# Scores of the even and the odd heads in one step on PE, 64x64 tiles interleaved, both masks ahead

## The chip, the cores and the metric

One Trainium2 chip. The same program runs on its 8 cores, each with 2 of the 16 sequences of 256 tokens. The time is in device microseconds (us), that of the slowest core. All times below are us unless marked ns.

## What is computed

The input is normalised (layer norm without weights), then goes through two branches. One is a decoder-like attention with a causal mask and a tanh. The other is two layers of local attention (8 heads of 64, windows of 64 tokens, each window sees itself and the one before) and a gated FFN. The answer is `x + s * silu(f)`, with `s` and `f` the two branches. What the change touches is the local attention's score:

```python
bq = q.reshape(b, h, w, WINDOW, d) * QK_SCALE          # q, k: l2-normalised, scaled, rotated
bk, bv = (look_around(bk), look_around(bv))            # the window before, and the window
sim = jnp.einsum('bhwid,bhwjd->bhwij', bq, bk)
mask = (i < j) | (i > j + WINDOW) | (j == -1)
sim = jnp.where(mask, -jnp.finfo(sim.dtype).max, sim)
attn = jax.nn.softmax(sim, axis=-1)
out = jnp.einsum('bhwij,bhwjd->bhwid', attn, bv)
```

## The kernel before

The work is cut into tiles of 128 tokens: 4 tiles a core and layer, 8 in all. Every step of the attention and of the FFN runs once for each of these; they are called item 0 to item 7 here, and tile n of the FFN follows item n of the attention. Even items are the first half of a sequence, odd items the second, whose first window also sees the last window of the tile before.

Each engine has a list of steps. Their order is written out by hand in the table `ORDER` (L47 to L134): a number for each step and item, over all engines together; `in_order` sorts an engine's steps by it, and the engine runs them strictly one after the other. Engines wait for each other by semaphores that count up, so a step whose input is late holds up all that stands behind it on its engine. PSUM has 8 banks with fixed uses. `S_EVEN` and `S_ODD` hold the scores of four heads each, [128 tokens x 4 x 128 keys], and later the transposed probabilities of the same heads.

The steps that matter, in the order in which an item goes through them:
- `scores_even`, `scores_odd` on PE (`scores`, L971 to L1003): a bf16 mask matmul over the whole bank (L984), then for each of 4 heads two fp32 products, for the two windows of the tile. A head's 64 channels are rows 0 to 63 (even) or 64 to 127 (odd) of `qT` and `kT`; a window's 64 tokens are the column half of the array. So even heads use the upper row half, odd heads the lower one, and each head's two products use the two column halves. L992 and L994 are these products in even items, L998 and L1001 in odd items. Each fp32 product is two matmul instructions in the trace.
- `max_even`, `max_odd` on DVE (L765), behind the semaphore `s_ready`.
- `exps_even`, `exps_odd` on ACT (L577): four exponentials each.
- `inverse_sums`, `norm_even` and `norm_odd` on DVE (L773, L779).
- `p_transpose_even`, `p_transpose_odd` on PE (L1008), into the banks of the scores.
- `p_copy_even`, `p_copy_odd` on ACT (L586): the transposed probabilities to SBUF, which sets a bank free; they count `pT_copied` up.
- `apply_values` on PE (L1026 to L1029), `o_copy` on ACT (L593), `output` on PE (L1038), `x_add` on DVE (L790).
- The FFN: `shift` (PE L1056), statistics on DVE (L798 to L689), `rstd` on POOL (L428), `ffn_norm` (DVE L692), `norm_transpose` (PE L1072), `norm_copy` (ACT L601), three parts of `up` (PE L1090), `gelu` (ACT L613) and `hidden` (DVE L818), `down` (PE L1099), `ffn_add` (DVE L827). ACT loads a table whenever it goes from exponentials to gelu or back.

A bank is free for the scores of item n when the probabilities of item n − 1 were copied out of it. So the even head waits for `p_copy_even` of the item before, the odd head for `p_copy_odd`:

```python
if n:
    pe.wait_ge(pT_copied, 2 * n - 1 + e)
```

Of the kernel before, what the change touches and what calls it, by code (L numbers as in the profile page):

```python
# [47 lines left out]
    "keep_busy": [1, 2, 3, 4, 5, 7, 9, 11, 15, 18, 20, 39, 41, 61, 82, 93],  # L48
    "x_transpose": [17, 30, 70, 91, 244, 301, 351, 413],
    "k_project": [24, 53, 78, 143, 249, 322, 370, 439],  # L50
    "q_project": [32, 67, 105, 127, 254, 314, 363, 427],
    "dec_tokens": [36, 114],
    "dec_query": [43, 101],
    "v_project": [46, 64, 121, 213, 296, 356, 414, 476],
    "dec_scores": [58, 130],
    "dec_transpose": [73, 162],
    "q_transpose": [90, 124, 171, 218, 303, 366, 425, 470],
    "dec_context": [95, 173],
    "k_transpose": [98, 139, 187, 245, 323, 380, 433, 487],
    "scores_even": [110, 149, 193, 258, 337, 391, 448, 497],  # L60
    "scores_odd": [117, 155, 199, 283, 345, 410, 452, 500],
    "p_transpose_even": [134, 179, 216, 306, 377, 436, 474, 520],
    "p_transpose_odd": [147, 190, 219, 317, 390, 443, 477, 524],
    "apply_values": [164, 208, 267, 324, 400, 456, 491, 530],
    "output": [175, 228, 280, 352, 420, 467, 505, 541],
    "shift": [186, 239, 291, 361, 431, 498, 522, 549],
    "norm_transpose": [198, 257, 310, 375, 451, 519, 534, 565],
    "up": [204, 206, 226, 265, 272, 276, 319, 332, 335, 383, 388, 398, 461, 482, 484, 526, 528, 538, 551, 555, 561,
        570, 573, 575],
    "down": [235, 293, 342, 407, 508, 546, 567, 585],  # L70
    "keep_busy_late": [553, 559, 579, 582],
    "exp_table": [0, 21, 33, 83, 111, 347, 501],
    "round_weights": [14, 22, 27, 80, 85, 233],
    "token_shift": [19, 34, 72, 97, 246, 304, 355, 418],
    "k_square": [29, 57, 99, 150, 255, 328, 376, 446],
    "dxw_copy": [40, 118],
    "q_square": [44, 74, 112, 148, 262, 318, 369, 435],
    "dq_copy": [49, 107],
    "dec_masks": [51],
    "v_copy": [59, 109, 137, 227, 307, 365, 432, 495],  # L80
    "win_masks": [62],
    "dec_exps": [66, 153],
    "dpT_copy": [77, 167],
    "q_copy": [94, 133, 180, 237, 311, 373, 428, 483],
    "k_copy": [102, 144, 189, 247, 331, 386, 437, 492],
    "exps_even": [120, 160, 202, 286, 348, 411, 458, 504],
    "exps_odd": [126, 174, 209, 295, 359, 421, 466, 510],
    "p_copy_even": [140, 184, 241, 316, 382, 441, 480, 523],
    "p_copy_odd": [152, 192, 251, 320, 396, 450, 486, 527],
    "tanh": [157, 229],  # L90
    "o_copy": [172, 224, 274, 336, 415, 464, 502, 536],
    "norm_copy": [200, 259, 315, 379, 453, 521, 544, 568],
    "gelu": [220, 222, 230, 269, 279, 281, 327, 338, 339, 392, 394, 403, 478, 490, 494, 532, 539, 542, 554, 560,
        563, 574, 577, 581],
    "gelu_table": [232, 261, 277, 278, 399, 488, 489, 533],
# [1146 lines left out]
```

## Time and profile before

| | before |
|---|---|
| time, median of 3 runs | 133.22 us (132.93, 133.22, 133.47) |
| span of the profiled execution, slowest core | 131.6 us (cores 129.1 to 131.6) |
| busy: PE, PEld | 113.8, 87.1 |
| busy: DVE, ACT, POOL | 101.4, 98.0, 82.7 |
| share of the chain that ended last: PE, DVE, issue, POOL, ACT | 24%, 14%, 9%, 6%, 5% |
| mask matmuls L984 on PE | 16, 0.38 each |
| instructions | 3039 |

The span runs from the first to the last instruction of the slowest core. The profile lists no time of its own for that execution; the times of the three runs also hold what lies around the span. PE is TensorE's matmuls, PEld its weight loads, DVE VectorE, ACT ScalarE, POOL GpSimd. Matmuls are pipelined, so a matmul's duration overlaps that of the next; the distance from start to start tells what one costs PE.

### The profile page before, as it was taken

Reading aid. Unit: us, or ns where it says so; the run is one execution under the profiler, and the core shown is the slowest. Engines: PE = TensorE matmul, PEld = TensorE weight load, DVE = VectorE, ACT = ScalarE, POOL = GpSimd, SP = SyncE. Lnnn points to the kernel's source line nnn. Section 1 sums busy time; section 2 is a strip of 40 time slices with the busy share of each in tenths; the row PEclk is TensorE's granted clock in tenths of the full one; section 3 lists DMA queues with packets and bytes.
Section 4 is the critical chain, followed back from the end, with each engine's and each line's share of the span. In section 5 each row is a group of like instructions: output and inputs, shape, how many; then the busy total and the mean of one; then the engine's idle time right before and its main releaser. Section 6 shows DMA issues by size and latency. Waiting matters only on the chain.

```text
span 131.6 us, 3039 instructions; the slowest of 8 cores (129.1 to 131.6 us)
## 1 busy us (share of the span) xinstructions
PE 113.8 (86%) x970; PEld 87.1 (66%) x972; DVE 101.4 (77%) x269; ACT 98.0 (74%) x298; POOL 82.7 (63%) x78
## 2 busy tenths in 40 slices
PE   6648996699999798889969999599999989798890
PEld 2226664567878487758838878487867777697770
DVE  2368789988999767599895967889799954866773
ACT  4254575959999399865986999598996989886440
POOL 0377779996679599948991875569839960410100
PEclk9975799999999999999995999999999999999998
DMA  6699962030000000300000000300000003000001
GB/s 67 216 282 292 313 194 91 4 85 2 0 0 5 0 0 0 87 0 0 0 2 7 0 0 0 80 5 0 0 0 5 2 2 68 17 0 20 5 20 40
DMA packets 3743, 6.29 MB, mean 48 GB/s; under 512 B 542, under 2 KB 1694, under 8 KB 3728
## 3 DMA queue, kind: packets, MB, share of 16 engines
q1 hardware_dynamic: 3728, 6.10, 17.1%
q8 instruction: 8, 0.13, 0.4%
q14 instruction: 7, 0.06, 0.2%
HBM read 4.79 MB, written 0.26 MB: 38 GB/s over the span
## 4 chain that ended last, share of the span: by engine, by line
PE 24%; DVE 14%; issue 9%; POOL 6%; ACT 5%; DVEq 1%; POOLq 1%; ACTq 0%
PE psum L1090 5%; DVE hn L692 4%; PE psum L998 3%; POOL k_rnorm L441 3%; DVE prob L779 3%; PE psum L1008 2%; PE psum L1099 2%; PE psum L1026 2%; PE psum L1038 1%; PE psum L984 1%; ACT L613 1%; POOL rstd L428 1%; PE psum L994 1%; DVE nmax L765 1%; ACT prob L577 1%
## 5 line engine op out<-in xcount | busy, mean ns | idle before, releaser
L577 ACT ACTIVATE prob<-psum,nmax 128x128 f32<-128x128 f32 x64 | 22.6, 368 | 1.4 <-DVE nmax L765 1.2
L428 POOL TENSOR_TENSOR rstd<-var_eps,minus_half 128x1 f32<-128x1 f32 x12 | 7.0, 587 | 17.6 <-DVE var_eps L689 17.6
L441 POOL TENSOR_TENSOR k_rnorm<-k_ssq_c,minus_half 128x8 f32<-128x8 f32 x8 | 13.6, 1698 | 5.0 <-DVE k_ssq_c L727 4.9
L447 POOL TENSOR_TENSOR q_rnorm<-q_ssq_c,minus_half 128x8 f32<-128x8 f32 x8 | 13.1, 1644 | 4.9 <-DVE q_ssq_c L739 4.7
L926 PE MATMUL psum<-wqkv_hi,hT_hi 128*128 128x512 f32 x24 | 12.7, 527 | 4.0 <-POOL wqkv_lo L435 2.3
L1090 PE MATMUL psum<-hnT,w_sb 128*114 128x128 f32 (+1 forms) x96 | 14.2, 286 | 1.0 <-DVE hidT L818 0.9
L779 DVE TENSOR_TENSOR prob<-prob,rden 128x512 f32<-128x512 f32 x16 | 14.3, 896 | 0.4
L765 DVE TENSOR_REDUCE nmax<-psum 128x4 f32<-128x512 f32 x16 | 11.0, 688 | 4.6 <-PE psum L1001 2.5
L1090 PEld LDWEIGHTS psum<-hnT,w_sb 128*114 128x114 f32 (+1 forms) x96 | 12.1, 183 | 2.2 <-issue 1.8
L577 ACT ACTIVATION_READ_ACCUMULATOR prob<-psum,nmax 128x1 f32 x64 | 13.2, 207 | 0.0
L455 POOL TENSOR_TENSOR qab<-qa,qb 128x512 f32<-128x512 f32 x8 | 10.2, 1274 | 3.8 <-DVE qb L749 3.6
L613 ACT ACTIVATE gl<-psum,b_sb 114x128 f32<-114x128 f32 (+1 forms) x24 | 8.5, 364 | 5.1 <-PE psum L1090 4.8
L818 DVE SCALAR_TENSOR_TENSOR hidT<-psum,b_sb,gl 114x128 f32<-114x128 f32 (+1 forms) x24 | 8.0, 345 | 5.1 <-ACT gl L613 4.9
L1008 PE MATMUL psum<-ident,prob 128*128 128x128 f32 x64 | 10.4, 287 | 1.7 <-DVE prob L779 1.7
L472 POOL TENSOR_TENSOR kab<-ka,kb 128x512 f32<-128x512 f32 x8 | 10.9, 1361 | 0.5 <-DVE kb L758 0.5
L586 ACT ACTIVATE pT<-psum 128x512 f32<-128x512 f32 x16 | 9.5, 595 | 1.7 <-PE psum L1008 1.3
L1008 PEld LDWEIGHTS psum<-ident,prob 128*128 128x128 f32 x64 | 7.7, 146 | 3.8 <-DVE prob L779 2.8
L929 PE MATMUL psum<-wqkv_hi,hT_lo 128*128 128x512 f32 x24 | 10.3, 427 | 0.0
L927 PE MATMUL psum<-wqkv_lo,hT_hi 128*128 128x512 f32 x24 | 10.2, 426 | 0.0
L435 POOL TENSOR_TENSOR wqkv_lo<-wqkv_sb,wqkv_hi 128x512 fp32r<-128x512 f32 x6 | 7.7, 1278 | 2.6 <-ACT wqkv_hi L516 2.5
L480 POOL TENSOR_TENSOR krot<-kab,k_rnorm 128x512 f32<-128x512 f32 x8 | 8.8, 1095 | 0.6
L463 POOL TENSOR_TENSOR qrot<-qab,q_rnorm 128x512 f32<-128x512 f32 x8 | 8.8, 1103 | 0.4
(122 smaller groups left out, 338.9 us busy)
## 6 DMA issues: line engine op xcount, KB each, us to landing
wqkv_sb<-in_wqkv SPq DMA_DIRECT2D x6, 256.0 KB, 10.3
v_mid<-v_sb SPq DMA_DIRECT2D x8, 128.0 KB, 2.7
w_sb<-in_w SPq DMA_DIRECT2D x1, 682.0 KB
wo_sb<-in_wo SPq DMA_DIRECT2D x1, 512.0 KB, 10.0
late_sb<-in_late SPq DMA_DIRECT2D x1, 450.5 KB, 9.4
decode_sb<-in_decode SPq DMA_DIRECT2D x1, 448.0 KB, 7.5
rotate_sb<-in_rotate SPq DMA_DIRECT2D x1, 384.0 KB, 5.5
w_sb<-in_w SPq DMA_DIRECT2D x1, 342.0 KB
```

The source lines that it names most:

```text
L441: pool.tensor_tensor(k_rnorm[:, n % NT, :], k_ssq_c[:, n % 2], minus_half[:], ALU.pow).then_inc(k_rnorm_ready, 1)
L447: pool.tensor_tensor(q_rnorm[:, n % NT, :], q_ssq_c[:, n % 2], minus_half[:], ALU.pow).then_inc(q_rnorm_ready, 1)
L455: pool.tensor_tensor(qab[:, n % 2], qa[:, n % 2], qb[:, n % 2], ALU.add).then_inc(q_summed, 1)
L472: pool.tensor_tensor(kab[:, n % 2], ka[:, n % 2], kb[:, n % 2], ALU.add).then_inc(k_summed, 1)
L577: ins = act.activation(prob[:, n % 2, e, j * P:(j + 1) * P], S[e][:, j * P:(j + 1) * P], ACT.Exp, bias=nmax[:, n % 2, e, j:j + 1], accum_o ...
L765: dve.tensor_reduce(nmax[:, n % 2, e, :], S[e].rearrange("p (j k) -> p j k", j=4), AXX, ALU.max, negate=True).then_inc(nmax_ready, 1)
L779: dve.tensor_tensor(pr, pr, rden[:, n % 2, e, :].unsqueeze(2).broadcast_to([P, 4, P]), ALU.mult).then_inc(pn_ready, 1)
L926: pe.matmul(bank, hi, wqkv_hi[:, l, i], start=True, stop=False)
L927: pe.matmul(bank, hi, wqkv_lo[:, l, i], start=False, stop=False)
L929: pe.matmul(bank, lo, wqkv_hi[:, l, i], start=False, stop=True).then_inc(done, 1)
L1008: ins = pe.transpose(S[e][:, c * P:(c + 1) * P], prob[:, n % 2, e, c * P:(c + 1) * P], ident[:])
L1090: ins = pe.matmul(bank[0:H, cols], w1_sb[:, l, f], hnT[:, n % 2], start=True, stop=True)
```

## The change

Both heads' scores become one step, `scores`, at the place in the order that `scores_even` had; `scores_odd` goes from the table, and every other number in it stays. Inside the step the two masks come first, each with its wait, and then for each of 4 heads' columns four products: first window of the even and the odd head, second window of the even and the odd head. Each bank's `s_ready` is counted up at its last product, so both come at the step's end. In the table (whose lines are else only indented anew):

```diff
-    "scores_even": [110, 149, 193, 258, 337, 391, 448, 497],
-    "scores_odd": [117, 155, 199, 283, 345, 410, 452, 500],
+        "scores": [110, 149, 193, 258, 337, 391, 448, 497],
```

and in the code:

```diff
@@ -968,7 +967,7 @@
                     ins = pe.transpose(T[:, c * P:(c + 1) * P], krot[:, n % 2, c * P:(c + 1) * P], ident[:])
                 ins.then_inc(kT_ready, 1)
 
-            def scores(n, e):
+            def scores(n):
 
 
                 l, s, t, u = place(n)
@@ -976,31 +975,33 @@
                 pe.wait_ge(dec_mask_made, 1)
                 pe.wait_ge(qT_copied, n + 1)
                 pe.wait_ge(kT_copied, n + 1)
-                if n:
-                    pe.wait_ge(pT_copied, 2 * n - 1 + e)
-                elif e:
-                    pe.wait_ge(hT_lo_ready, NT)
-                r = slice(e * DH, (e + 1) * DH)
-                pe.matmul(S[e].rearrange("p (j k) -> p j k", j=4), ident_bf[:],
-                          win_mask[:, t, :].unsqueeze(1).broadcast_to([P, 4, P]), start=True,
-                          stop=False, skip_group_check=True)
+                for e in range(2):
+                    if n:
+                        pe.wait_ge(pT_copied, 2 * n - 1 + e)
+                    elif e:
+                        pe.wait_ge(hT_lo_ready, NT)
+                    pe.matmul(S[e].rearrange("p (j k) -> p j k", j=4), ident_bf[:],
+                              win_mask[:, t, :].unsqueeze(1).broadcast_to([P, 4, P]), start=True,
+                              stop=False, skip_group_check=True)
                 for j in range(4):
-                    first, second = qT[r, n % 2, j, 0:WIN], qT[r, n % 2, j, WIN:P]
-                    o = S[e][:, j * P:(j + 1) * P]
-                    if t == 0:
-
-                        pe.matmul(o[0:WIN, 0:WIN], first, kT[r, s, j, 0:WIN], start=False, stop=j == 3,
-                                  skip_group_check=True)
-                        ins = pe.matmul(o[WIN:P, :], second, kT[r, s, j, 0:P], start=False, stop=j == 3,
+                    for e in range(2):
+                        r = slice(e * DH, (e + 1) * DH)
+                        o = S[e][:, j * P:(j + 1) * P]
+                        first = qT[r, n % 2, j, 0:WIN]
+                        if t == 0:
+                            pe.matmul(o[0:WIN, 0:WIN], first, kT[r, s, j, 0:WIN], start=False, stop=j == 3,
+                                      skip_group_check=True)
+                        else:
+                            pe.matmul(o[0:WIN, :].rearrange("p (w k) -> p w k", w=2), first,
+                                      kT[r, s, j, :].rearrange("p (w k) -> p w k", k=WIN)[:, 2:0:-1, :], start=False,
+                                      stop=j == 3, skip_group_check=True)
+                    for e in range(2):
+                        r = slice(e * DH, (e + 1) * DH)
+                        ins = pe.matmul(S[e][WIN:P, j * P:(j + 1) * P], qT[r, n % 2, j, WIN:P],
+                                        kT[r, s, j, t * P:(t + 1) * P], start=False, stop=j == 3,
                                         skip_group_check=True)
-                    else:
-
-                        pe.matmul(o[0:WIN, :].rearrange("p (w k) -> p w k", w=2), first,
-                                  kT[r, s, j, :].rearrange("p (w k) -> p w k", k=WIN)[:, 2:0:-1, :], start=False,
-                                  stop=j == 3, skip_group_check=True)
-                        ins = pe.matmul(o[WIN:P, :], second, kT[r, s, j, P:2 * P], start=False, stop=j == 3,
-                                        skip_group_check=True)
-                ins.then_inc(s_ready, 1)
+                        if j == 3:
+                            ins.then_inc(s_ready, 1)
 
             def p_transpose(n, e):
                 pe.wait_ge(pn_ready, 2 * n + e + 1)
@@ -1153,7 +1154,7 @@
                     "keep_busy": keep_busy, "keep_busy_late": keep_busy_late, "x_transpose": x_transpose,
                     "q_project": q_project, "k_project": k_project,
                     "v_project": v_project, "q_transpose": q_transpose, "k_transpose": k_transpose,
-                    "scores_even": lambda n: scores(n, 0), "scores_odd": lambda n: scores(n, 1),
+                    "scores": scores,
                     "p_transpose_even": lambda n: p_transpose(n, 0), "p_transpose_odd": lambda n: p_transpose(n, 1),
                     "apply_values": apply_values, "output": output, "shift": shift,
                     "norm_transpose": norm_transpose, "up": lambda i: up(*divmod(i, NHC)), "down": down,
```

What moves on PE is shown at two places. In brackets stand the semaphores that an instruction waits for. First item 5, PE, before: the end of the even head's products, then the third part of `up` of FFN tile 3 (113 columns), `apply_values` of item 4, `down` of tile 3, the odd head's mask and products.

```order
L998 MATMUL psum<-kT,qT 64x128
L1001 MATMUL psum<-kT,qT 64x128
L1090 MATMUL psum<-hnT,w_sb 113x128 [waits hid_ready,hnT_copied]
L1090 MATMUL psum<-hnT,w_sb 113x128
L1026 MATMUL psum<-pT,v_sb 64x128 [waits x_done,pT_copied,v_copied]
L1026 MATMUL psum<-pT,v_sb 64x128 x7
L1099 MATMUL psum<-w_sb,hidT 128x128 [waits hid_ready] x3
L984 MATMUL psum<-win_mask,ident_bf 128x512 [waits kT_copied,qT_copied,pT_copied,dec_mask_made,win_mask_made]
L998 MATMUL psum<-kT,qT 64x128
L1001 MATMUL psum<-kT,qT 64x128
```

The same place with the change (its lines are L983 for the mask, L995 and L1000 for the products, L1091 for `up`):

```order
L983 MATMUL psum<-win_mask,ident_bf 128x512 [waits kT_copied,qT_copied,pT_copied,dec_mask_made,win_mask_made]
L983 MATMUL psum<-win_mask,ident_bf 128x512 [waits pT_copied]
L995 MATMUL psum<-kT,qT 64x128 x2
L1000 MATMUL psum<-kT,qT 64x128 x2
L995 MATMUL psum<-kT,qT 64x128 x2
L1000 MATMUL psum<-kT,qT 64x128 x2
L995 MATMUL psum<-kT,qT 64x128 x2
L1000 MATMUL psum<-kT,qT 64x128 x2
L995 MATMUL psum<-kT,qT 64x128 x2
L1000 MATMUL psum<-kT,qT 64x128 x2
L1091 MATMUL psum<-hnT,w_sb 113x128 [waits hid_ready,hnT_copied]
L1091 MATMUL psum<-hnT,w_sb 113x128
```

The odd mask, with its wait for `pT_copied`, and the odd products now stand ahead of `up`, the values and `down`. Second, item 2 on PE, before: the even head's last products, `norm_transpose` of FFN tile 0, the odd head, `up`.

```order
L992 MATMUL psum<-kT,qT 64x64
L994 MATMUL psum<-kT,qT 64x128
L1072 MATMUL psum<-ident,hn 128x128 [waits hn_ready]
L984 MATMUL psum<-win_mask,ident_bf 128x512 [waits kT_copied,qT_copied,pT_copied,dec_mask_made,win_mask_made]
L992 MATMUL psum<-kT,qT 64x64
L994 MATMUL psum<-kT,qT 64x128
L992 MATMUL psum<-kT,qT 64x64
L994 MATMUL psum<-kT,qT 64x128
```

With the change (L1073 is `norm_transpose`):

```order
L983 MATMUL psum<-win_mask,ident_bf 128x512 [waits kT_copied,qT_copied,pT_copied,dec_mask_made,win_mask_made]
L983 MATMUL psum<-win_mask,ident_bf 128x512 [waits pT_copied]
L992 MATMUL psum<-kT,qT 64x64 x2
L1000 MATMUL psum<-kT,qT 64x128 x2
L992 MATMUL psum<-kT,qT 64x64 x2
L1000 MATMUL psum<-kT,qT 64x128 x2
L992 MATMUL psum<-kT,qT 64x64 x2
L1000 MATMUL psum<-kT,qT 64x128 x2
L992 MATMUL psum<-kT,qT 64x64 x2
L1000 MATMUL psum<-kT,qT 64x128 x2
L1073 MATMUL psum<-ident,hn 128x128 [waits hn_ready]
L1091 MATMUL psum<-hnT,w_sb 114x128 [waits hnT_copied,ffn_loaded]
```

`norm_transpose` now stands behind the odd head, and the even products stand behind the odd mask's wait.

## Rows read from the trace of the kernel before

**Rows 1.** The page's first part, all engines: busy us, share of the span, instructions.

```profile
PE 113.8 (86%) x970; PEld 87.1 (66%) x972; DVE 101.4 (77%) x269; ACT 98.0 (74%) x298; POOL 82.7 (63%) x78
```

**Rows 2.** Chain of waits around item 5: start us, us, what.

```profile
88.62 0.36 DVE hidT L818
89.12 0.68 PE psum L1090 x4
90.20 1.28 ACT L577
```

**Rows 3.** Timeline of PE, item 1: start us, us, engine, line, operation, tiles, shapes, count.

```profile
35.09 0.38 PE L984 MATMUL psum<-win_mask,ident_bf 128*128 128x512 bf16 x1
35.40 0.32 PE L998 MATMUL psum<-kT,qT 64*64 64x128 f32 x1
35.40 0.32 PE L1001 MATMUL psum<-kT,qT 64*64 64x128 f32 x1
36.22 0.27 PE L1001 MATMUL psum<-kT,qT 64*64 64x128 f32 x1
36.42 0.39 PE L984 MATMUL psum<-win_mask,ident_bf 128*128 128x512 bf16 x1
```

**Rows 4.** Timeline of PE, item 0, even head: its last products.

```profile
27.36 0.28 PE L992 MATMUL psum<-kT,qT 64*64 64x64 f32 x2
27.45 0.60 PE L994 MATMUL psum<-kT,qT 64*64 64x128 f32 x4
```

**Rows 5.** Timeline of PE, value product of item 3: first and last matmuls.

```profile
73.77 0.34 PE L1028 MATMUL psum<-pT,v_mid 128*64 128x64 f32 x4
74.64 0.33 PE L1029 MATMUL psum<-pT,v_sb 128*64 128x64 f32 x4
```

**Rows 6.** Timeline of ACT: `p_copy_odd` of items 0, 1, 4 and 5.

```profile
35.64 0.63 ACT L586 ACTIVATE pT<-psum 128x512 f32<-128x512 f32 x1
44.23 0.60 ACT L586 ACTIVATE pT<-psum 128x512 f32<-128x512 f32 x1 [0.85 <-PE psum L1008]
88.74 0.60 ACT L586 ACTIVATE pT<-psum 128x512 f32<-128x512 f32 x1
98.51 0.59 ACT L586 ACTIVATE pT<-psum 128x512 f32<-128x512 f32 x1
```

**Rows 7.** Timeline of PE: even masks of items 2, 5 and 6.

```profile
44.03 0.38 PE L984 MATMUL psum<-win_mask,ident_bf 128*128 128x512 bf16 x1
87.37 0.38 PE L984 MATMUL psum<-win_mask,ident_bf 128*128 128x512 bf16 x1
98.25 0.38 PE L984 MATMUL psum<-win_mask,ident_bf 128*128 128x512 bf16 x1
```

**Rows 8.** Timeline of DVE: even maxima of items 1, 2, 5 and 6.

```profile
36.53 0.69 DVE L765 TENSOR_REDUCE nmax<-psum 128x4 f32<-128x512 f32 x1
45.46 0.69 DVE L765 TENSOR_REDUCE nmax<-psum 128x4 f32<-128x512 f32 x1
88.89 0.68 DVE L765 TENSOR_REDUCE nmax<-psum 128x4 f32<-128x512 f32 x1
100.08 0.67 DVE L765 TENSOR_REDUCE nmax<-psum 128x4 f32<-128x512 f32 x1
```

**Rows 9.** Timeline of POOL: `rstd` of FFN tile 0, with the idle ahead of it.

```profile
44.30 0.56 POOL L428 TENSOR_TENSOR rstd<-var_eps,minus_half 128x1 f32<-128x1 f32 x1 [1.37 <-DVE var_eps L689]
```

**Rows 10.** Timeline of ACT, item 2: two even exponentials and the first odd one.

```profile
46.32 0.36 ACT L577 ACTIVATE prob<-psum,nmax 128x128 f32<-128x128 f32 x1
46.66 0.36 ACT L577 ACTIVATE prob<-psum,nmax 128x128 f32<-128x128 f32 x1
48.02 0.37 ACT L577 ACTIVATE prob<-psum,nmax 128x128 f32<-128x128 f32 x1 [0.21 <-DVE nmax L765]
```

**Rows 11.** Windows: us, busy (instructions) of PE, PEld, DVE, ACT, POOL, then granted clock.

```profile
66.00:69.30 3.30, 1.86 (x13) 1.12 (x11) 3.03 (x9) 2.81 (x11) 3.21 (x3) 1.00 0.01 2
69.30:72.50 3.20, 3.20 (x12) 2.81 (x13) 1.74 (x3) 2.11 (x5) 0.16 (x1) 0.52 0.03 8
```

More of the change, by code:

```diff
@@ new lines @@
+        "p_transpose_even": [134, 179, 216, 306, 377, 436, 474, 520],
+        "p_transpose_odd": [147, 190, 219, 317, 390, 443, 477, 524],
+        "apply_values": [164, 208, 267, 324, 400, 456, 491, 530],
+        "output": [175, 228, 280, 352, 420, 467, 505, 541],
+        "shift": [186, 239, 291, 361, 431, 498, 522, 549],
+        "norm_transpose": [198, 257, 310, 375, 451, 519, 534, 565],
+        "up": [204, 206, 226, 265, 272, 276, 319, 332, 335, 383, 388, 398, 461, 482, 484, 526, 528, 538, 551, 555,
@@ new lines @@
+        561, 570, 573, 575],
+        "down": [235, 293, 342, 407, 508, 546, 567, 585],
+        "keep_busy_late": [553, 559, 579, 582],
+        "exp_table": [0, 21, 33, 83, 111, 347, 501],
+        "round_weights": [14, 22, 27, 80, 85, 233],
+        "token_shift": [19, 34, 72, 97, 246, 304, 355, 418],
+        "k_square": [29, 57, 99, 150, 255, 328, 376, 446],
+        "dxw_copy": [40, 118],
+        "q_square": [44, 74, 112, 148, 262, 318, 369, 435],
+        "dq_copy": [49, 107],
+        "dec_masks": [51],
@@ new lines @@
+        "v_copy": [59, 109, 137, 227, 307, 365, 432, 495],
+        "win_masks": [62],
+        "dec_exps": [66, 153],
+        "dpT_copy": [77, 167],
+        "q_copy": [94, 133, 180, 237, 311, 373, 428, 483],
+        "k_copy": [102, 144, 189, 247, 331, 386, 437, 492],
+        "exps_even": [120, 160, 202, 286, 348, 411, 458, 504],
+        "exps_odd": [126, 174, 209, 295, 359, 421, 466, 510],
+        "p_copy_even": [140, 184, 241, 316, 382, 441, 480, 523],
+        "p_copy_odd": [152, 192, 251, 320, 396, 450, 486, 527],
@@ new lines @@
+        "tanh": [157, 229],
+        "o_copy": [172, 224, 274, 336, 415, 464, 502, 536],
+        "norm_copy": [200, 259, 315, 379, 453, 521, 544, 568],
+        "gelu": [220, 222, 230, 269, 279, 281, 327, 338, 339, 392, 394, 403, 478, 490, 494, 532, 539, 542, 554, 560,
+        563, 574, 577, 581],
+        "gelu_table": [232, 261, 277, 278, 399, 488, 489, 533],
+        "silu_tanh": [517, 569, 583, 589],
+        "in_stats": [6, 8, 42, 68],
+        "in_norm": [12, 28, 65, 86],
+        "hT_rest": [23, 47, 76, 104, 248, 309, 360, 422],
@@ new lines @@
+        "ffn_norm": [195, 253, 305, 372, 445, 511, 531, 562],
+        "hidden": [223, 225, 234, 271, 287, 288, 330, 340, 341, 395, 401, 405, 481, 493, 496, 535, 543, 545, 558,
+        564, 566, 578, 580, 584],
+        "ffn_add": [240, 298, 346, 412, 515, 550, 571, 587],
+        "half_answer": [537, 556, 576, 588],
+        "gated_sum": [540, 572, 586, 590],
+        "inverse_std": [10, 13, 48, 75, 191, 250, 299, 368, 440, 506, 529, 557],
+        "split_weights": [16, 26, 31, 215, 242, 252],
```

121 lines of the change are left out of this document (38 added, 83 removed).

## The prediction

> **What bounds the kernel now.** I read the page's share of each engine first [rows 1]: PE is busy for 86% of the span, DVE and ACT for about three quarters. That looks like a PE-bound kernel, but an average over stages with different limits says little, so the chain of waits comes next. The reader should see there that the end is set by hand-overs between engines. Around item 5 it runs from DVE's `hidden` at 88.62 to PE's last `up` matmuls at 89.12, to the gelu that takes them on ACT, to ACT's table load at 90.20 and on into the exponentials [rows 2]. PE stands in it because it answers a hand-over there, not because its work is long. So the question is less what PE saves than what the new order makes late.
>
> **The arithmetic of one item.** One head takes a mask matmul and eight products. Each fp32 product shows as two matmul instructions. In item 1 the mask starts at 35.09, the first products at 35.40 (0.31 later), the last one at 36.22, and the next mask at 36.42 [rows 3]: 0.31 + 0.82 + 0.20 = 1.33 for a head and 2.66 for both. The two column halves already run beside each other: L998 and L1001 start together, and a pair takes 0.11. The change would put the row halves beside each other too. No row of this kernel shows two row halves at once, so I bound it. At worst the pairs follow each other as now, 16 × 0.11 = 1.73 (fewer than four at a time). At best four share the time of a pair, 8 × 0.11 = 0.86. The nearest row on how fast PE can start small matmuls is the value product of item 3: its first matmuls start at 73.77 and the last four at 74.64 [rows 5], 28 starts in 0.87, 31 ns each, with the loads between them. Thirty-two at 31 ns are 0.96, and I take that, as it is a rate that PE has shown. Both heads then cost 0.31 (second mask, priced at most like mask to first product) + 0.31 + 0.96 + 0.20 = 1.78, and PE gains 2.66 − 1.78 = 0.88 an item.
>
> Whether four can run at once depends on whether a matmul may overtake one ahead of it in the program. In item 0 both L992 of the last column group start at 27.36, and four L994 are still to start from 27.45 [rows 4], although two of those four stand ahead of that L992 in the program. So a tile that is behind did not hold up another tile. The Trainium skill, "TensorE: Matmul & The Clock Gate", section "The mechanism", states the opposite: matmuls start and end strictly in program order. By that rule the second instruction of each product would hold back the next tile and the 1.73 would stand; the trace disagrees here, so it is only a rival below.
>
> **What the change moves: the wait.** Before, only the odd mask waited for ACT's copy of the previous item's odd probabilities (`p_copy_odd`). The even head could run ahead of it. Now both masks stand first, so every product of the item waits for that copy, and so does all of PE's later work. Whether that costs is read by comparing the start of an item's even mask with the end of that copy [rows 3, 6, 7]:
> - item 1: mask at 35.09, copy ends 35.64 + 0.63 = 36.27;
> - item 2: mask at 44.03, copy ends 44.83;
> - item 5: mask at 87.37, copy ends 88.74 + 0.60 = 89.34;
> - item 6: mask at 98.25, copy ends 99.10.
>
> In these four the copy is the later one. In items 3, 4 and 7 it is long done, and item 0 has none. After the copy, the odd mask starts; maxima of the even head started 1.44 after the mask (35.09 to 36.53, [rows 3, 8]) and the train is 0.14 longer (0.96 for 0.82), so they now start 1.58 after the copy, and PE's next work 1.47 after it. Against the old starts [rows 8] the even maxima are late by 37.85 − 36.53 = 1.3, 46.41 − 45.46 = 0.95, 90.92 − 88.89 = 2.0, and 100.68 − 100.08 = 0.6.
>
> **What of that reaches the end.**
> - *Items 1 and 2, +1.2.* Item 1's 1.3 shifts DVE's queue: its clips stand behind the maxima, POOL's powers behind these. POOL has 1.37 of idle ahead of `rstd` at 44.30 [rows 9], enough to swallow it; DVE's probabilities, which compete with POOL, may or may not. So between 0.1 and 1.3 is left when item 2's copy is due. There the even exponentials can start at 46.41 + 0.69 = 47.10 at the earliest; four at 0.34 bring the odd ones to 48.46, against 48.02 [rows 10]: 0.5 more with the hand-over. Together 0.6 to 1.8; I take the middle, 1.2, as nothing decides it. ACT then hands it on through gelu and the output projection to the next norm.
> - *Item 5, +1.7.* Behind the scores on PE stands `up` of FFN tile 3, third part, which started at 89.12 [rows 2]. It now starts at 89.34 + 1.47 = 90.81. Its gelu, the table load behind it and the exponentials follow in ACT's order, and that is the chain of rows 2. The even maxima (90.92 to 91.6) are done by the time that the load is through, so they add nothing. I see no idle behind this that could take it: 1.7 whole.
> - *Item 6, +0.6.* The even maxima were reached by DVE without waiting at 100.08; now they wait for PE. Bounds 0 and 0.6, and I take 0.6 because DVE runs without a pause from there.
> - *Items 0 and 3, +0.2.* No wait; but the even head ends 0.31 + 0.14 = 0.45 later, and so does what stood between the heads (a decoder product, `up`). Bounds 0 and 0.9 for the two; I take 0.1 each, as ACT was behind PE there.
> - *Items 4 and 7, −0.4.* No wait, PE is in the chain, and 0.88 each could be gained. But ACT takes the even exponentials first and these start 0.45 later, so odd scores that come earlier find ACT busy for 1.36 (four at 0.34). Bounds 0 and −0.88 each; I take −0.2.
>
> Also moved past other work: the odd head now stands ahead of a decoder product (item 0), two `norm_transpose` (2 and 6), `up`, values and output (3), `down` (4), `up`, values and `down` (5) and `shift` (7). These carry their waits with them. No DMA is issued by a moved step, and SP's and POOL's queues keep their order; POOL only sees its inputs move. Nothing else costs: two tile switches become one and that is inside the 1.78.
>
> Sum: 1.2 + 1.7 + 0.6 + 0.2 − 0.4 = +3.3 on a span of 131.6. The median of the runs is 133.22, 1.6 above the span of the profiled execution, for what lies around its first and last instruction; I keep that distance: **136.5 us**. The own range by the bounds: lowest 0.6 + 1.7 + 0 + 0 − 1.76 = +0.5, highest 1.8 + 1.7 + 0.6 + 0.9 = +5.0, that is 133.7 to 138.2.
>
> **Rivals.**
> - *PE's gain pays, and the waits are swallowed.* It speaks for it that PE is the busiest engine and that POOL had idle of 1.37 behind item 1. If the waits of items 1, 2 and 6 vanish in such idle and PE's 0.88 counts whole in items 3, 4 and 7, the sum is 1.7 − 2.64 = −0.9: 132.3, faster. The point from which it decides is the table load of item 5, [rows 2]: its delay of 1.7 must be less than what the PE-bound stretches hand back. Against it: ACT's order of even before odd. Chance 0.13.
> - *It cancels.* The same with half of each: waits 2.1, gains 2.1, 133.2 within 0.6. Chance 0.12.
> - *Four tiles do not run at once* (by the program-order rule above, or since row halves share something): the train is 1.73, PE gains almost nothing and every item that waits is 0.8 later, 3.2 more, and the −0.4 is gone: 140.1. Against it are rows 4. Chance 0.12.
> - *The clock falls.* PE now stands idle from about 87.7 to 89.3. In this trace the granted clock was 0.52 for 69.3 to 72.5, the 1.2 GHz level, after 3.3 us in which PE was busy for 1.86 [rows 11]. Such a stretch of 3.2 us holds half of the work that it would at 2.4 GHz, so another one costs 1.6: 138.1. Chance 0.07.
>
> **How the numbers follow.** The forecast holds 0.56. A measurement of this kernel can tell about 0.5%, 0.67 us, from no change. Faster by more: 0.12, the first rival. The same: 0.13, the second and the low edge of the forecast. Slower: 0.75. The range for 8 in 10 takes in the forecast's own 133.7 to 138.2, the fallen clock, most of the cancelling case and the near edge of the fourth-tile rival: 133.3 to 139.5.
>
> **What would show it.** In the profile of the changed kernel: 32 product instructions that start within about 1 us in each item, L992 or L995 of both heads together; PE idle, put down to ACT's pT, ahead of the second mask of items 1, 2, 5 and 6, the longest (over 1.5) in item 5; the third `up` of FFN tile 3 some 1.5 later against the gelu ahead of it; odd maxima of items 3, 4 and 7 no longer waiting for PE. I am wrong if the second mask follows the first at once in item 5, if products start in pairs as before, or if the time is under 133.3.

## The result, and the profile after

| | before | after |
|---|---|---|
| time, median of 4 runs each | 133.34 us (132.93 to 133.77) | 135.66 us (134.64 to 136.03) |
| ratio to before | | 1.0155, interval 1.0089 to 1.0221 |
| span of the profiled execution, slowest core | 131.6 | 133.9 |

The change makes the kernel slower by 2.3 us, by the ratio 2.1. Times and ratios here and below are of executions that were not in the chip's slower state, in which a die shows a lower clock, and a ratio is not exactly the quotient of the two medians. The prediction said 3.3 us, 136.5, with a range of 133.3 to 139.5. The sign and the range held; several terms of the sum did not, and they partly made up for each other, so that the total came this near is in part luck.

The page's first part, answering to [rows 1]:

```profile
PE 106.8 (80%) x970; PEld 79.7 (59%) x972; DVE 100.3 (75%) x269; ACT 96.6 (72%) x298; POOL 83.3 (62%) x78
```

PE is busy for 7.0 us less (113.8 before), in the same number of instructions, and the end still came later. The timeline of PE shows both halves of that. First item 0's masks, then item 1's masks and products (to set beside [rows 3]), then item 5's masks, the last products and `up`:

```profile
28.43 0.39 PE L983 MATMUL psum<-win_mask,ident_bf 128*128 128x512 bf16 x1
29.45 0.39 PE L983 MATMUL psum<-win_mask,ident_bf 128*128 128x512 bf16 x1 [0.63 <-DVE hT_lo L710]
...
37.77 0.38 PE L983 MATMUL psum<-win_mask,ident_bf 128*128 128x512 bf16 x1
39.01 0.39 PE L983 MATMUL psum<-win_mask,ident_bf 128*128 128x512 bf16 x1 [0.86 <-ACT pT L585]
39.33 0.33 PE L995 MATMUL psum<-kT,qT 64*64 64x128 f32 x2
39.34 0.33 PE L1000 MATMUL psum<-kT,qT 64*64 64x128 f32 x2
...
40.14 0.28 PE L995 MATMUL psum<-kT,qT 64*64 64x128 f32 x2
40.16 0.28 PE L1000 MATMUL psum<-kT,qT 64*64 64x128 f32 x2
40.36 0.55 PE L1141 MATMUL psum<-ident,dp 128*128 128x128 f32 x3
...
88.43 0.38 PE L983 MATMUL psum<-win_mask,ident_bf 128*128 128x512 bf16 x1
90.45 0.39 PE L983 MATMUL psum<-win_mask,ident_bf 128*128 128x512 bf16 x1 [1.64 <-ACT pT L585]
...
91.59 0.28 PE L1000 MATMUL psum<-kT,qT 64*64 64x128 f32 x2
91.80 0.69 PE L1091 MATMUL psum<-hnT,w_sb 128*113 128x128 f32 x4
```

Each products' row has `x2`: the even and the odd head start together, and both windows 0.01 apart. So four tiles do run at once. The 32 product instructions of both heads start between 39.33 and 40.16, 0.83, which is what one head took in [rows 3] (0.82). The prediction took 0.96 and had 0.86 as its best bound.

And the second mask waits: 0.86 for ACT's copy in item 1, 1.64 in item 5, as the prediction described. It also waits in item 0, 0.63 for DVE's `hT_lo`, and that the prediction had excluded. In item 6 it waits 0.53. In item 2, where a wait was forecast too, it has none: PE waits there 0.32 ahead of the first mask, for ACT's `kT`. The odd maxima of items 3, 4 and 7 no longer wait for PE, as forecast (0.30, 0.29 and 0.46 before).

What the wait of item 5 does to ACT, in ACT's timeline (the copy, the third gelu, the table load; before it was [rows 2] and [rows 6]):

```profile
89.79 0.60 ACT L585 ACTIVATE pT<-psum 128x512 f32<-128x512 f32 x1
...
92.53 0.37 ACT L612 ACTIVATE gl<-psum,b_sb 113x128 f32<-113x128 f32 x1 [2.07 <-PE psum L1091]
92.91 1.28 ACT L576 ACT_TABLE_LOAD   x1
```

and in DVE's timeline (`hT_lo` of item 0, the odd normalisation of item 1, the even maxima of item 5):

```profile
28.80 0.58 DVE L710 TENSOR_TENSOR hT_lo<-psum,hT_hi 64x128 fp32r<-64x128 f32 x2
...
45.57 0.69 DVE L778 TENSOR_TENSOR prob<-prob,rden 128x512 f32<-128x512 f32 x1
...
91.92 0.69 DVE L764 TENSOR_REDUCE nmax<-psum 128x4 f32<-128x512 f32 x1 [1.89 <-PE psum L1000]
```

From the even mask to the table load it is now 92.91 − 88.43 = 4.48; before it was 90.20 − 87.37 = 2.83 [rows 2, 7]. The load is 1.65 late, against the 1.7 forecast. But the gelu ends at 92.90 and the even maxima at 92.61, almost together. The profile alone does not tell which of the two holds the load.

On this core, core 2, the granted clock did not fall after PE's new idle: in the 40 slices of the page's second part, 3.35 us each, it is down only in slices 3 to 6, before 20.1 and so ahead of item 0's first mask.

```profile
PEclk9975579999999999999999999999999999999999
```

On core 6 of the same execution it did. Windows, read as in [rows 11], with item 5's first mask at 85.87:

```profile
85.80:89.52 3.72, 2.08 (x39) 1.30 (x37) 1.44 (x4) 2.09 (x5) 3.51 (x4) 1.00 0.00 0
89.52:92.93 3.41, 3.41 (x24) 2.83 (x23) 2.42 (x6) 2.66 (x8) 2.35 (x3) 0.50 0.00 0
```

From 89.52 to 92.93 the clock stood at its 1.2 GHz level, and the stretch that holds item 5's scores (to tile 4 in the table below) took 17.70 instead of 16.94. On core 3 PE was as busy from 85.80 to 89.52 (2.08), and its clock stayed at 1.00. So in this execution the clock fell on one core of eight and cost it 0.8; what decided it is open.

### The profile page after: what moved, and what is told of

The parts are those of the page before. It is cut to its first block, busy times and chain, and to the rows that moved or that the text cites. A ratio compares the mean times of both kernels' runs of the same rounds, so it can differ in the third digit from the quotient of the medians.

```text
span 133.9 us, 3023 instructions; the slowest of 8 cores (131.0 to 133.9 us)
## 1 busy us (share of the span) xinstructions
PE 106.8 (80%) x970; PEld 79.7 (59%) x972; DVE 100.3 (75%) x269; ACT 96.6 (72%) x298; POOL 83.3 (62%) x78
## 4 chain that ended last, share of the span: by engine, by line
PE 16%; ACT 15%; issue 10%; DVE 10%; POOL 6%; POOLq 0%; DVEq 0%; ACTq 0%
ACT prob L576 5%; PE psum L1091 4%; DVE hn L691 3%; POOL k_rnorm L440 3%; PE psum L1100 2%; ACT pT L585 2%; ACT gl L612 2%; ACT L612 2%; PE psum L1009 1%; PE psum L995 1%; PE psum L983 1%; PE psum L1073 1%; PE psum L1000 1%; POOL rstd L427 1%; ACT L618 1%
## 5 line engine op out<-in xcount | busy, mean ns | idle before, releaser
L1091 PE MATMUL psum<-hnT,w_sb 128*114 128x128 f32 (+1 forms) x96 | 13.9, 280 | 1.3 <-ACT hnT L600 0.6
L576 ACT ACTIVATION_READ_ACCUMULATOR prob<-psum,nmax 128x1 f32 x64 | 13.8, 216 | 0.0
L1091 PEld LDWEIGHTS psum<-hnT,w_sb 128*114 128x114 f32 (+1 forms) x96 | 11.7, 177 | 2.5 <-issue 2.1
L454 POOL TENSOR_TENSOR qab<-qa,qb 128x512 f32<-128x512 f32 x8 | 10.7, 1336 | 3.2 <-DVE qb L748 3.1
L1039 PE MATMUL psum<-wo_sb,oT 128*128 128x128 f32 x64 | 8.8, 280 | 1.5 <-ACT oT L592 1.5
L1009 PEld LDWEIGHTS psum<-ident,prob 128*128 128x128 f32 x64 | 7.1, 141 | 3.7 <-DVE prob L778 3.2
```

Of the source, the lines that this page charges most:

```text
L454: pool.tensor_tensor(qab[:, n % 2], qa[:, n % 2], qb[:, n % 2], ALU.add).then_inc(q_summed, 1)
L576: ins = act.activation(prob[:, n % 2, e, j * P:(j + 1) * P], S[e][:, j * P:(j + 1) * P], ACT.Exp, bias=nmax[:, n % 2, e, j:j + 1], accum_o ...
L1009: ins = pe.transpose(S[e][:, c * P:(c + 1) * P], prob[:, n % 2, e, c * P:(c + 1) * P], ident[:])
L1091: ins = pe.matmul(bank[0:H, cols], w1_sb[:, l, f], hnT[:, n % 2], start=True, stop=True)
```

## The experiments

All of them use one form of the kernel, in which a list says which items have both heads in one step and in which order the products are issued. Items that are not in the list run as before, two steps at the old places:

```diff
+MERGED = [3, 4, 7]
+PRODUCTS = [(j, half, e) for j in range(4) for half in range(2) for e in range(2)]
...
+        "scores_odd": [117, 155, 199, 283, 345, 410, 452, 500],
...
+                if n not in MERGED:
+                    return one_head(n, 0)
```

To place a gain or loss I cut the trace of each kernel at fixed marks: PE's first mask of item 0, the starts of the `norm_transpose` of the FFN tiles, and the end of the last sum. The whole is shorter than the span because the stretch ahead of the first mask varies with the arrival of the inputs. Behind tile 0 these stretches repeat from core to core within about 0.1, apart from cores with a stretch at the lower clock. The first one does not: with item 0 in one step it differs by up to 1.2 (18.81 to 19.98 in f3), else by up to 0.5 on single cores (18.92 to 19.46 in f4). The values are of one undisturbed core of each kernel. In us:

| kernel (items in one step) | mask 0 to tile 0 | to 1 | to 3 | to 4 | to 5 | to the end | whole |
|---|---|---|---|---|---|---|---|
| before (none) | 19.03 | 12.42 | 25.60 | 14.56 | 15.48 | 14.60 | 101.69 |
| after (all) | 20.60 | 12.03 | 25.02 | 16.94 | 14.53 | 14.41 | 103.53 |
| e1 (all, heads in turn) | 20.37 | 11.73 | 26.00 | 17.93 | 14.45 | 14.51 | 105.00 |
| e2 (3, 4, 7) | 19.03 | 12.41 | 25.04 | 14.56 | 15.55 | 14.41 | 101.00 |
| e3 (all, item 5 behind `up`) | 20.60 | 12.02 | 25.04 | 17.16 | 14.54 | 14.41 | 103.77 |
| e4 (all but 5) | 20.60 | 12.03 | 25.04 | 15.48 | 14.61 | 14.41 | 102.17 |
| f1 (3, 4, 7, heads in turn) | 18.92 | 12.42 | 26.02 | 14.57 | 15.75 | 14.53 | 102.21 |
| f2 (1, 2, 3, 4, 7) | 19.71 | 12.02 | 25.04 | 14.57 | 15.57 | 14.41 | 101.32 |
| f3 (0, 3, 4, 7) | 19.97 | 12.42 | 25.04 | 14.57 | 15.55 | 14.41 | 101.96 |
| f4 (3, 4, 6, 7) | 19.03 | 12.42 | 25.03 | 15.50 | 14.61 | 14.41 | 101.00 |
| g1 (0, 3, 4, 6, 7; `hT_lo` earlier) | 18.14 | 12.39 | 25.05 | 15.49 | 14.61 | 14.41 | 100.09 |
| g2 (3 to 7) | 19.04 | 12.41 | 25.05 | 16.93 | 14.53 | 14.41 | 102.37 |
| g3 (3 to 7; copy earlier) | 18.92 | 12.42 | 25.03 | 16.56 | 14.53 | 14.41 | 101.87 |
| h1 (3, 4, 6, 7; `hT_lo` earlier) | 19.04 | 12.41 | 25.04 | 15.49 | 14.61 | 14.41 | 101.00 |

In the expectations W is the theory of the waits, on which the prediction rested. Ratios are to the kernel before, on the same chip.

**e1: the interleaving taken away, both masks still first.**

```diff
-MERGED = [3, 4, 7]
-PRODUCTS = [(j, half, e) for j in range(4) for half in range(2) for e in range(2)]
+MERGED = [0, 1, 2, 3, 4, 5, 6, 7]
+PRODUCTS = [(j, half, e) for e in range(2) for j in range(4) for half in range(2)]
```

> Both masks first and one step, as in the change, but all eight products of the even head, then all eight of the odd head: the moved wait alone, without the interleaving. Theory W (the time is lost at the moved wait, and four tiles at once give PE time back): PE's train of products gets 0.86 longer again (16 pairs at 0.11 for 8 groups of four), so item 5 loses 0.86 more and items 3, 4 and 7 lose what they gained; 138.0 to 139.0 us, ratio to the kernel before 1.035 to 1.043. Rival I (the interleaving is what costs, since it ends the even head later): at or under the changed kernel, ratio 1.016 or less. If PE lets the odd head's products overtake the even head's, the starts are four at a time here too and the time is that of the changed kernel.

Measured: 137.42 to 133.02, ratio 1.0327 (1.0249 to 1.0406), a little under the forecast. PE's timeline in item 1 (L999 is the first window, L991 the second):

```profile
37.20 0.39 PE L981 MATMUL psum<-win_mask,ident_bf 128*128 128x512 bf16 x1 [0.80 <-ACT pT L589]
37.52 0.32 PE L991 MATMUL psum<-kT,qT 64*64 64x128 f32 x1
...
38.01 0.27 PE L991 MATMUL psum<-kT,qT 64*64 64x128 f32 x1
38.02 0.32 PE L999 MATMUL psum<-kT,qT 64*64 64x128 f32 x1
...
38.40 0.27 PE L991 MATMUL psum<-kT,qT 64*64 64x128 f32 x1
38.50 0.27 PE L999 MATMUL psum<-kT,qT 64*64 64x128 f32 x1
...
38.84 0.27 PE L991 MATMUL psum<-kT,qT 64*64 64x128 f32 x1
```

The first product of a head lasts 0.32, so I read that the odd head begins at 38.02, when five of the even head's eight pairs have started. From there to 38.40 the heads are mixed, and the last four odd pairs run alone. The products start between 37.52 and 38.84, 1.32 instead of 0.83. So PE lets a tile overtake others, though the odd head did not start at once. W holds in direction: without the interleaving the waits stay and the price is higher, but the train grew by 0.49 and not by the 0.86 expected. In item 5 the table load is 0.50 later than in the change, which is the longer train; the stretch to tile 4 is 1.0 longer, and where its other half arises I did not separate. On five of the eight cores of this execution the granted clock stood at 0.50 behind item 5's wait, from 89.4 to 90.9 on, and their stretch to tile 4 took 18.68 to 21.58; the value in the table is of a core where it did not fall.

**e2: only the items in which the copy is long done.** The form as printed above, `MERGED = [3, 4, 7]`.

> The merged step in items 3, 4 and 7 alone, where the copy of the odd probabilities was long done; items 0, 1, 2, 5 and 6 keep two steps at their old places. Theory W: no wait is added and the gains of items 4 and 7 stay, about 0.5 and 1.0: 131.6 to 132.6 us, ratio 0.987 to 0.995. Rival I (later even maxima cost in every merged item, 0.2 to 0.4 each): ratio 1.002 to 1.010. Rival that PE's gain is never on the path: 0.997 to 1.003.

Measured: 131.86 to 133.02, ratio 0.9915 (0.9868 to 0.9962). W holds. Nearly all of it comes between tiles 1 and 3 (25.60 to 25.04, most of it behind tile 2, where item 4's scores stand) and in the last stretch (14.60 to 14.41).

**e3: all items in one step, but item 5's step behind the third `up`.**

```diff
-        "scores": [110, 149, 193, 258, 337, 391, 448, 497],
+        "scores": [110, 149, 193, 258, 337, 399, 448, 497],
```

> The changed kernel with the merged step of item 5 put behind the third up of FFN tile 3 (399 instead of 391 in the table). The prediction's own reading of item 5 (the blocked up sets the 1.7, the maxima add nothing): 1.5 to 1.7 less than the changed kernel, ratio 0.999 to 1.006. Rival M (the table load ahead of the exponentials waits for the even maxima as well as for the gelu ahead of it, and these are as late): nothing comes back, ratio 1.013 to 1.019, with the table load waiting for DVE's maxima.

Measured: 134.97 to 133.02, ratio 1.0141 (1.0094 to 1.0188): nothing came back. ACT's timeline of item 5:

```profile
88.78 0.60 ACT L589 ACTIVATE pT<-psum 128x512 f32<-128x512 f32 x1
...
89.86 0.37 ACT L616 ACTIVATE gl<-psum,b_sb 113x128 f32<-113x128 f32 x1 [0.42 <-PE psum L1118]
92.11 1.28 ACT L580 ACT_TABLE_LOAD   x1 [1.88 <-DVE nmax L768]
```

and DVE's:

```profile
91.34 0.69 DVE L768 TENSOR_REDUCE nmax<-psum 128x4 f32<-128x512 f32 x1 [2.33 <-PE psum L991]
```

The gelu is through at 90.23, no longer held by `up`, and the load still waits 1.88, until the even maxima end at 92.03. The load carries the wait of the exponentials behind it. So the prediction's reading of item 5 fell: it put the delay on `up` and its gelu alone and said that the maxima "add nothing", because the load would run meanwhile. It doesn't. In the changed kernel the two ways from the late copy to the load end 0.29 apart (92.61 and 92.90), so to free the longer one could give no more than that; and here the third `up` stands ahead of the scores, so that the maxima start 1.96 behind the copy's end (89.38) and not 1.53 (90.39).

**e4: all but item 5.** `MERGED = [0, 1, 2, 3, 4, 6, 7]`.

> The changed kernel with item 5 alone as before: even head at 391, odd head at 410, all other items merged. Theory W: neither up nor the even maxima of item 5 wait for the copy, so 1.7 to 2.4 come back: 133.3 to 134.0 us, ratio 0.999 to 1.005. If item 5's wait were hidden and the cost sat in items 1, 2 and 6: ratio 1.012 to 1.018.

Measured: 133.06 to 133.02, ratio 0.999 (0.9936 to 1.0044). W holds: item 5 is most of the loss.

**f1: e2 with the heads in turn.** The order of e1 with `MERGED = [3, 4, 7]`.

> The merged step in items 3, 4 and 7 alone (as in e2), but the even head's eight products before the odd head's: what e2 gains without the interleaving. Theory: the gain of e2 (ratio 0.9915) comes from four tiles at once; the train is 1.32 long here (e1's trace, where the odd head's products start before the even head's are through) for 0.86 with the interleaving, so about half of the gain goes: ratio 0.994 to 1.000. Rival (the gain comes from one mask and one tile switch less between the heads, or from the odd head's earlier place): the same as e2, 0.989 to 0.993.

Measured: 132.93 to 133.33, ratio 0.9964 (0.9921 to 1.0006). By the time more than half of e2's gain is gone, by the trace all of it and more (102.21, against 101.00 in e2 and 101.69 before). So e2's gain comes mostly from the four tiles at once, not from the merged step as such.

**f2: e2 and items 1 and 2.** `MERGED = [1, 2, 3, 4, 7]`.

> e2 with items 1 and 2 merged as well, whose products then wait for the copy of the odd probabilities. Theory W with the sizes of the prediction: 1.2 more than e2, ratio 0.998 to 1.003. Rival (the 1.1 that the changed kernel loses before item 3 is item 0's wait for the last hT_lo, which the prediction did not see): the same as e2, 0.989 to 0.994.

Measured: 132.23 to 133.33, ratio 0.9921 (0.9884 to 0.9959), inside the rival's range. By the trace items 1 and 2 cost 101.32 − 101.00 = 0.3, not 1.2. Where the wait went is seen at item 1. Before, in DVE's timeline the odd normalisation:

```profile
41.93 1.55 DVE L779 TENSOR_TENSOR prob<-prob,rden 128x512 f32<-128x512 f32 x1
```

and POOL's, the step beside it (`rstd`, which follows, is [rows 9]):

```profile
41.67 1.26 POOL L455 TENSOR_TENSOR qab<-qa,qb 128x512 f32<-128x512 f32 x1
```

In the changed kernel the normalisation took 0.69 (45.57, above), and POOL paid:

```profile
45.60 1.79 POOL L454 TENSOR_TENSOR qab<-qa,qb 128x512 f32<-128x512 f32 x1
47.35 0.56 POOL L427 TENSOR_TENSOR rstd<-var_eps,minus_half 128x1 f32<-128x1 f32 x1
```

Counted from item 0's mask, the even maxima of item 1 are 2.16 later than before (40.48 − 28.43 against 36.53 − 26.64), of which 0.95 is item 0's; 1.2 is the wait, close to the 1.3 forecast. At `rstd` the same count gives 47.35 − 28.43 against 44.30 − 26.64, 1.26, less 0.95: 0.3. POOL's idle of 1.37 is gone. That is the idle which the prediction named, and which it did not count on. And DVE wins back on the odd normalisation (0.69 for 1.55) most of what its maxima lost.

**f3: e2 and item 0.** `MERGED = [0, 3, 4, 7]`.

> e2 with item 0 merged as well. The prediction had 0.1 for item 0 and no wait: ratio 0.990 to 0.994. The changed kernel's trace shows its second mask 0.63 late there, for DVE's last hT_lo; if that reaches the end it is 0.5 to 1.1 more than e2, ratio 0.995 to 1.000.

Measured: 132.72 to 133.33, ratio 0.9946 (0.9893 to 0.9999), which does not tell the two apart. By the trace item 0 costs 0.95, where the prediction had 0.1. This is the loss on five of the eight cores, where the second mask waits 0.62 to 0.64 and the first stretch takes 19.97 or 19.98. On core 4 the masks follow each other without a wait, and it takes 18.81:

```profile
26.50 0.61 PE L981 MATMUL psum<-win_mask,ident_bf 128*128 128x512 bf16 x2
```

So it is the wait that costs, and more than the 0.62 of it arrives. On core 0, DVE's even normalisation of item 0 now starts behind a product of POOL (DVE's timeline, then POOL's):

```profile
32.38 1.66 DVE L782 TENSOR_TENSOR prob<-prob,rden 128x512 f32<-128x512 f32 x1
```

```profile
32.23 1.26 POOL L458 TENSOR_TENSOR qab<-qa,qb 128x512 f32<-128x512 f32 x1
```

In the kernel before, on core 0, it started at 31.16, ahead of POOL's product at 31.45, and took 0.87. Counted from the first mask it starts 0.43 later now, lasts 0.79 longer, and the odd one behind it is 0.28 shorter (0.69 for 0.97): 0.94 together.

**f4: e2 and item 6.** `MERGED = [3, 4, 6, 7]`.

> e2 with item 6 merged as well. The prediction had 0.6 for its wait: ratio 0.995 to 0.998. The traces read by the transposes of the norm say that what is lost at item 6 is back by item 7 (0.9 late there, and 0.9 less from there to the next): the same as e2, 0.989 to 0.994.

Measured: 131.67 to 133.33, ratio 0.9879 (0.9841 to 0.9917); whole as in e2, 101.00. Item 6 costs nothing. Tile 4's `norm_transpose` starts 0.94 later, because it now stands behind the odd head, and tile 5's is back in time. Where the wait went is seen on DVE: the maxima start 0.53 late (15.59 after tile 3's `norm_transpose`, against 15.06 in e2), but the clip behind them, `k_ssq_c`, ends in time. The clip in e2, then in f4, in DVE's timelines:

```profile
100.54 0.79 DVE L730 TENSOR_SCALAR k_ssq_c<-k_ssq 128x8 f32<-128x8 f32 x1
```

```profile
99.85 0.25 DVE L730 TENSOR_SCALAR k_ssq_c<-k_ssq 128x8 f32<-128x8 f32 x1
```

In both kernels it ends 0.03 after POOL's product `qrot` does (at 101.30 and 100.07), so the delay took the place of time that the clip lost beside POOL in e2.

**g1: f4 with item 0, its wait taken away.** DVE computes the last `hT_lo` ahead of a clip that took 0.96:

```diff
-MERGED = [3, 4, 6, 7]
+MERGED = [0, 3, 4, 6, 7]
...
-        "hT_rest": [23, 47, 76, 104, 248, 309, 360, 422],
+        "hT_rest": [23, 47, 76, 102.5, 248, 309, 360, 422],
```

> Items 0, 3, 4, 6 and 7 merged, with DVE's last hT_lo of layer 1 put ahead of the clip that stood before it (102.5 for 104 in the table). Theory: item 0 is late because its odd mask waits for that hT_lo; the clip takes up to 0.96, so 0.3 to 0.5 of the 0.5 to 1.0 that item 0 costs come back: from item 0's first mask to the first transpose of the norm 19.1 to 19.5 us (19.5 to 20.0 in f3, 18.95 where item 0 is apart), ratio 0.988 to 0.994. Rival (the merged step itself costs there, as the decoder product and the even maxima stand behind it): 19.5 or more as before, ratio 0.993 to 0.998.

Measured: 131.70 to 132.88, ratio 0.9885 (0.9841 to 0.9928). In f3's timelines of PE and, behind it, DVE:

```profile
26.83 0.39 PE L981 MATMUL psum<-win_mask,ident_bf 128*128 128x512 bf16 x1
27.84 0.39 PE L981 MATMUL psum<-win_mask,ident_bf 128*128 128x512 bf16 x1 [0.62 <-DVE hT_lo L714]
```

```profile
26.32 0.96 DVE L730 TENSOR_SCALAR k_ssq_c<-k_ssq 128x8 f32<-128x8 f32 x1
27.20 0.58 DVE L714 TENSOR_TENSOR hT_lo<-psum,hT_hi 64x128 fp32r<-64x128 f32 x2
```

In g1's, the masks now one row of two, and DVE's order turned:

```profile
26.55 0.61 PE L981 MATMUL psum<-win_mask,ident_bf 128*128 128x512 bf16 x2
```

```profile
26.05 0.58 DVE L714 TENSOR_TENSOR hT_lo<-psum,hT_hi 64x128 fp32r<-64x128 f32 x2
26.66 0.35 DVE L730 TENSOR_SCALAR k_ssq_c<-k_ssq 128x8 f32<-128x8 f32 x1
```

The first stretch goes from 19.97 to 18.14, 0.9 under the kernel before. It was to be 19.1 to 19.5: more came back than the wait. As in f2, this is seen at item 1, in DVE's and POOL's timelines. On core 0 the odd normalisation starts 0.03 ahead of POOL's product:

```profile
41.62 0.69 DVE L782 TENSOR_TENSOR prob<-prob,rden 128x512 f32<-128x512 f32 x1
```

```profile
41.65 1.79 POOL L458 TENSOR_TENSOR qab<-qa,qb 128x512 f32<-128x512 f32 x1
```

On core 2 of the same execution it starts 0.12 behind it:

```profile
42.12 1.69 DVE L782 TENSOR_TENSOR prob<-prob,rden 128x512 f32<-128x512 f32 x1
```

```profile
42.00 1.26 POOL L458 TENSOR_TENSOR qab<-qa,qb 128x512 f32<-128x512 f32 x1
```

The first stretch takes 19.28 on core 2 and 18.12 to 18.18 on the seven others, which are all as core 0.

**h1: the same order of DVE, item 0 apart.** g1 with `MERGED = [3, 4, 6, 7]`.

> g1 with item 0 apart again, DVE's hT_lo still ahead of the clip: whether g1's gain is that of the order on DVE or of the merged step once its wait is gone. Theory: the step's gain on PE is hidden at item 0, so from item 0's first mask to the first transpose of the norm it is g1's 18.15 within 0.15, ratio 0.984 to 0.990. Rival (the four tiles at once give 0.4 or more at item 0): 18.5 to 18.95, ratio 0.988 to 0.993.

Measured: 134.04 to 134.49, ratio 0.9954 (0.9915 to 0.9993); first stretch 19.04. Both are outside either forecast. The time does not settle it: by the trace h1 is as long as f4 (101.00), whose ratio was 0.9879 on another chip. My theory, that DVE's new order was what gave the extra, fell: alone it gives nothing. On core 1 of h1 the odd normalisation of item 1 starts at 41.16, behind POOL's product at 41.02, and takes 1.68. Counted from the first mask it starts 15.25 there and 15.07 on core 0 of g1. So item 0 in one step, once it doesn't wait, is worth 0.2 at that point, and the 0.9 comes of DVE being there just ahead of POOL, which it was on seven cores of eight.

**g2: f4 and item 5.** `MERGED = [3, 4, 5, 6, 7]`.

> Items 3 to 7 merged: f4 with item 5 added, the price of item 5 by itself. Theory W: 1.3 to 1.7 more than f4 (0.988), ratio 0.997 to 1.002, the table load ahead of the exponentials 1.3 to 1.7 later against the gelus before it. Rival (the cost of item 5 depends on items 0 to 2 being late): under 0.993.

Measured: 133.67 to 132.88, ratio 1.0044 (1.0001 to 1.0087), a little more than expected. By the trace item 5 costs 102.37 − 101.00 = 1.4.

**g3: g2 with the copy for which item 5 waits placed earlier on ACT.**

```diff
-        "p_copy_odd": [152, 192, 251, 320, 396, 450, 486, 527],
+        "p_copy_odd": [152, 192, 251, 320, 391.5, 450, 486, 527],
```

> g2 with ACT's copy of the odd probabilities of item 4 put ahead of the table load and the two gelus (391.5 for 396). Theory W (item 5 costs what its products wait for this copy): the copy starts 1.2 earlier, the gelus 0.5 to 1.1 later, and about 0.9 comes back: ratio 0.990 to 0.996, PE's idle ahead of item 5's second mask under 0.6 (1.64 in the changed kernel). Rival (it is the merged step's own length, or the blocked up alone): no change against g2 or slower, since the gelus are later.

Measured: 133.15 to 132.88, ratio 1.0016 (0.9964 to 1.0068). g2's timeline of ACT, then g3's:

```profile
84.81 1.28 ACT L616 ACT_TABLE_LOAD   x1
...
89.74 1.28 ACT L580 ACT_TABLE_LOAD   x1
```

```profile
84.69 0.60 ACT L589 ACTIVATE pT<-psum 128x512 f32<-128x512 f32 x1 [0.66 <-PE psum L1036]
85.30 1.28 ACT L616 ACT_TABLE_LOAD   x1
...
88.58 1.28 ACT L580 ACT_TABLE_LOAD   x1
```

The odd mask's wait falls from 1.64 to 0.47 (g3's mask at 85.34), but ACT now waits 0.66 for the transposes ahead of the copy, and the gelus stand behind that. Counted from the even mask (85.25 and 84.49) the exponentials' load comes 4.49 and 4.09 later: 0.4 back, not the 0.9 expected. The wait can be moved, not removed, by this edit. Another bank for the scores was not tried, as all eight are in use.

## Why the prediction was right, and where it wasn't

- **The train of products.** Right: row halves overlap, and somewhat better than taken (0.83 for 0.96). The Trainium skill, "TensorE: Matmul & The Clock Gate", section "The mechanism", has matmuls start strictly in program order; the trace disagrees here, as odd products of e1 start at 38.02 with three pairs of the even head, ahead of them in the program, still to start.
- **The wait.** Right in items 1 and 5, in place and in size at its origin (1.2 for 1.3 at item 1's maxima, 1.65 for 1.7 at item 5's load), and in item 6 in place (0.53); in item 2 the second mask did not wait. What the prediction mis-sized is how much of a wait arrives. In each place it shows in an instruction of DVE beside one of POOL: item 0's even normalisation went from 0.87 to 1.66, item 1's odd one from 1.55 to 0.69, item 5's even one from 1.01 to 0.69 (f4, g2), and the clip of item 6 from 0.79 to 0.25.
- **Items 1 and 2, +1.2 forecast, +0.3 measured (f2).** Failed in size: "I take the middle, 1.2, as nothing decides it". POOL's idle and DVE's shorter normalisation decided it, and the lower bound of 0.6 was too high as well.
- **Item 5, +1.7 forecast, +1.4 measured (g2 less f4).** Right in size; the step "so they add nothing" was wrong (e3). The load waited for the maxima as well. The order of ACT's instructions, read with the semaphores each waits for, would have told.
- **Item 6, +0.6 forecast, 0 measured (f4).** Failed. DVE "runs without a pause from there" was taken as proof that a delay passes on. Here it was absorbed before tile 5, at a clip that took 0.79 in e2: the odd normalisation of item 6 starts 19.95 after tile 3's `norm_transpose` in e2 and 20.04 in f4.
- **Item 0, "No wait", +0.1 forecast, +0.95 measured (f3).** Failed. The odd mask has a wait in item 0 too, for `hT_lo_ready`; the diff shows it in `elif e`. I asked only about the copy.
- **Items 3, 4 and 7, −0.3 forecast in sum, −0.69 measured (e2).** Under-sized, inside the bounds: item 4 alone gave about 0.5. Why it is this much and not the whole 0.88 of PE's gain I did not test.

Summed, the measured terms are 0.95 + 0.3 + 1.4 + 0 − 0.69 = +2.0, and the trace of the change is 103.53 − 101.69 = +1.84 longer. They add up to about 0.1, so no large further cost is hidden on an undisturbed core. The time differs by 2.3, by the ratio 2.1 with an interval of 1.2 to 2.9. Against the sum of the terms the forecast of 3.3 was about 1.4 too high: 0.9 from items 1 and 2, 0.6 from item 6, 0.3 from item 5 and 0.4 from items 3, 4 and 7 too much, 0.85 from item 0 too little.

Of the rivals, PE's gain is real where nothing waits (e2, f4), but smaller than the waits when all items are merged. The second rival's "waits 2.1, gains 2.1" does not follow from its halves, which are 1.7 + 0.9 = 2.6 and 1.3. The fallen clock, a rival with a chance of 0.07, came on one core of eight behind the stretch where PE now idles, at 0.8 where 1.6 was forecast, but not on the slowest core. Best by time are f4 (0.9879) and g1 (0.9885), which the times do not tell apart; by the trace g1 is 0.9 shorter on seven of eight cores.

## What to carry to other kernels

Two steps in one have the wait of the later input, and everything queued behind the pair inherits it; list every wait of both halves, the special case of the first item too, and merge only where the later wait is over by then. When you price a delay, follow it to the next place where an engine idles or two engines compete, before you carry it to the end: in g1 a shift of 0.2 decided over 0.9. An instruction that only prepares another, such as a table load, may wait for that one's inputs.

## What the runs showed of the hardware

- DVE's product of two SBUF tensors took 0.69 when it started 0.03 ahead of POOL's, and 1.55 when POOL had started 0.26 before it; POOL's took 1.79 and 1.26. The Trainium skill, "SBUF — State Buffer", section "Who interferes with whom", states that such a DVE instruction and a POOL instruction that reads SBUF contend, and that the one which issues first holds the port while the other blocks. The trace agrees: a shift of a few tenths changed who paid, and within one execution of g1 one core differs in this from the seven others.
- Four 64x64 fp32 tiles take the time of two: 32 instructions start in 0.83, 16 did in 0.82.
- With the heads in turn, the odd head overtook the even one, but began 0.50 after it, and the two took 1.32.
